# Transposed attention scores from a PE transpose of (maximum − score), in place of a second score product

**Trace summary.** One profiled execution on the slowest core, in us unless ns is written; L12 is line 12 of the kernel. 1 busy time (PEld: TensorE's weight loads), 2 busy tenths in 40 slices (PEclk: granted clock), 3 DMA queues, 4 the chain that ended last, 5 costly groups with the idle time before them and its releaser, 6 DMA issues. The chain is left out here.

```text
span 1105.3 us, 22651 instructions; the slowest of 8 cores (1099.9 to 1105.3 us)
## 1 busy us (share of the span) xinstructions
PE 1007.4 (91%) x7548; PEld 872.8 (79%) x7548; DVE 784.8 (71%) x1561; ACT 790.6 (72%) x2524; POOL 663.5 (60%) x816
## 2 busy tenths in 40 slices
PE   4599999999999999889998999999999998878698
PEld 3388888989898999788888889898989888844443
DVE  4354976787778778776787678867877788766654
ACT  3359787869787888577965888788878876543343
POOL 2242585958586858574867558776876777581000
PEclk9579999999999999889998999999999999889899
DMA  3133132204220432012310432042213221000000
GB/s 90 31 81 67 34 85 74 65 10 97 58 51 9 99 76 53 7 38 69 73 34 2 97 84 53 12 95 55 55 27 89 62 49 39 11 20 1 5 6 10
DMA packets 39490, 54.52 MB, mean 49 GB/s; under 512 B 11280, under 2 KB 29136, under 8 KB 39248
## 3 DMA queue, kind: packets, MB, share of 16 engines
q1 hardware_dynamic: 39216, 52.78, 20.5%
q10 hardware_dynamic: 160, 0.30, 0.1%
HBM read 5.85 MB, written 1.05 MB: 6 GB/s over the span
## 5 line engine op out<-in xcount | busy, mean ns | idle before, releaser
L1207 PE MATMUL bank<-kv_part,pick 128*128 128x256 f32 x1536 | 257.8, 304 | 5.5 <-DVE k_selected L1377 4.7
L1207 PEld LDWEIGHTS bank<-kv_part,pick 128*128 128x128 f32 x1536 | 210.6, 194 | 16.9 <-issue 6.8
L1186 PEld LDWEIGHTS bank<-v_block_mean,prob_t 128*128 128x128 f32 x1536 | 190.8, 194 | 8.9 <-issue 4.7
L1186 PE MATMUL bank<-v_block_mean,prob_t 128*128 128x34 f32 x1536 | 194.4, 272 | 2.8 <-ACT prob_t L969 1.6
L1458 DVE TENSOR_REDUCE o_tok<-v_prod 128x128 f32<-128x512 f32 (+2 forms) x120 | 113.1, 949 | 71.6 <-POOL v_prod L467 56.7
L452 POOL TENSOR_TENSOR v_prod<-v_sel,exps 128x512 f32<-128x512 f32 x128 | 134.8, 1053 | 32.0 <-DVE o_tok L1458 17.1
L813 POOL TENSOR_TENSOR v_prod<-tok_queries,tok_keys 128x256 f32<-128x256 f32 (+1 forms) x64 | 102.1, 1608 | 77.8 <-DVE exps L1417 64.3
L1364 DVE TENSOR_REDUCE c_scores<-bank 128x2 f32<-128x512 f32 (+1 forms) x192 | 131.7, 686 | 19.7 <-PE bank L1137 14.7
L1377 DVE TENSOR_TENSOR k_selected<-bank,tok_queries 128x256 f32<-128x256 f32 x256 | 104.3, 418 | 58.3 <-ACT v_sel L879 58.0
L879 ACT ACTIVATE v_sel<-bank 128x256 f32<-128x256 f32 x256 | 103.5, 404 | 50.6 <-PE bank L1207 48.9
L977 ACT ACTIVATE pick<-bank 128x512 fp32r<-128x512 f32 x192 | 119.3, 621 | 8.2 <-PE bank L1172 1.6
(11 more groups left out here) (280 smaller groups left out, 2290.2 us busy)
## 6 DMA issues: line engine op xcount, KB each, us to landing
q_stack<-q_parts SPq DMA_DIRECT2D x256, 128.0 KB, 2.3
k_stack<-k_part SPq DMA_DIRECT2D x256, 32.0 KB, 1.9
prev_keys<-tok_keys SPq DMA_DIRECT2D x32, 63.5 KB
prev_values<-tok_values_gates SPq DMA_DIRECT2D x32, 63.5 KB
w_in<-attn_w SPq DMA_DIRECT2D x4, 396.0 KB, 3.7
q_parts<-moe_w SPq DMA_DIRECT2D x1, 1024.0 KB, 6.1
conv_w_raw<-conv_w SPq DMA_DIRECT2D x2, 288.0 KB, 4.9
tokens_dram<-tokens SPq DMA_DIRECT2D x2, 256.0 KB, 2.0
```

The costliest lines, as they stand in the source:

```text
L1186: last = mm(PV[:, i * VW:(i + 1) * VW], prob_t[k % 2][:, tile_cols(f * len(tiles) + i)], vc[g][:, f, head, :], start=f == 0, stop=f == nk - 1)
L1207: last = mm(GA[n % 2][:, t * 2 * GD:(t + 1) * 2 * GD], pick[k % 2][:, tile_cols(f * len(tiles) + j - tiles[0])], cols, start=f == 0 and a ...
```

**Timings so far.**

- time, median of 3: 1112.29 us (1108.69 to 1114.64)
- profiled execution, span of the slowest core: 1105.3 us
- PE busy: 1007.4 us, 91%
- PE weight loads busy: 872.8 us, 79%
- DVE busy: 784.8 us, 71%
- ACT busy: 790.6 us, 72%
- POOL busy: 663.5 us, 60%
- attention stage: about 60 to 955 us

**Computes.**

```python
kc = kb.mean(3)                                   # key blocks
sc = jnp.einsum('bhsd,bhnd->bhsn', q, kc) * scale
pc = msoftmax(sc, cmask)                          # softmax over key blocks
oc = jnp.einsum('bhsn,bhnd->bhsd', pc, vc)        # compressed output
sel_scores = jnp.where(not_own, pc, -1.0)
top_idx = jax.lax.top_k(sel_scores, NSEL - 1)[1]  # one more block besides the own one
...                                               # attention over the selected blocks
of = jnp.einsum('bhsk,bhskd->bhsd', pf, sv)
...                                               # window attention, gates, output product
```

**Change tried.** ACT or DVE now writes `below` = maximum − score into SBUF, query on the partitions, and PE transposes it (`turn`, four 128x128 float32 transposes in each unit). Units of 4 tiles have the differences made by DVE (one operation of 128x512 behind the maximum), units of 2 tiles by ACT (two operations of 128x256, with the maximum as bias). `scores_t`, the splitting of the maximum (`max_parts`), the transposed masks and the rounded identities are gone. The exponential and the mark take a negative scale. The scores of the next unit now wait for `below_ready` instead of `max_ready`, and on ACT `below_max` stands earlier in the step than `max_parts` did. One layer-norm buffer now shares its place with `h`.

```diff
+                def below_max(gi, g, k):
+                    head, tiles, nk = unit(k)
+                    if nk == 1:
+                        return
                     act.wait_ge(m["max_ready"], gi * UNITS + k + 1)
-                    copy(high[:, js, head], c_sc[g][:, 0, js, head]).then_inc(m["high_max"], 1)
-                    act.wait_ge(m["high_max"], gi * UNITS + k + 1)
-                    for j in tiles:
-                        last = nc.scalar.activation(low[:, j, head:head + 1], c_sc[g][:, 0, j, head:head + 1], ACT.Identity,
-                                                    bias=high[:, j, head:head + 1].bitcast(F32), scale=-1.0)
-                    last.then_inc(m["low_max"], 1)
+                    if gi * UNITS + k >= 2:
+                        act.wait_ge(m["turned"], gi * UNITS + k - 1)
+                    for i, j in enumerate(tiles):
+                        cols = slice(i * nk * P, (i + 1) * nk * P)
+                        last = nc.scalar.activation(below[k % 2][:, cols], SC[:, cols], ACT.Identity,
+                                                    bias=c_sc[g][:, 0, j, head:head + 1], scale=-1.0)
+                    last.then_inc(m["below_ready"], 1)
...
-                    nc.scalar.activation(hot_t[k % 2][:], ST[:, :], ACT.Relu, bias=1.0, scale=STEEP).then_inc(m["hot_ready"], 1)
+                    nc.scalar.activation(hot_t[k % 2][:], ST[:, :], ACT.Relu, bias=1.0, scale=-STEEP).then_inc(m["hot_ready"], 1)
...
-                    nc.scalar.activation(prob_t[k % 2][:], ST[:, :], ACT.Exp, scale=SCALE).then_inc(m["prob_ready"], 1)
+                    nc.scalar.activation(prob_t[k % 2][:], ST[:, :], ACT.Exp, scale=-SCALE).then_inc(m["prob_ready"], 1)
...
                     if three:
                         keep_selected(*three, 0)
+                    if k < UNITS:
+                        below_max(gi, gi % GROUPS, k)
                     if two:
                         keep_compressed(*two)
                         pick_first(*two)
                     if three:
                         keep_selected(*three, 1)
-                    if k < UNITS:
-                        max_parts(gi, gi % GROUPS, k)
...
                     if u0 + k:
-                        pe.wait_ge(m["max_ready"], u0 + k)
+                        pe.wait_ge(m["below_ready"], u0 + k)
...
-                def scores_t(gi, g, k, follows):
+                def turn(gi, g, k, follows):
...
-                    pe.wait_ge(m["low_max"], u0 + k + 1)
+                    pe.wait_ge(m["below_ready"], u0 + k + 1)
                     for f in range(nk):
-                        mm(ST[:, f * w:(f + 1) * w], ks[:, head, tile_cols(f)], qs[:, head, tiles[0] * P:(tiles[-1] + 1) * P],
-                           start=f == 0, stop=False)
-                    mm(ST[:, (nk - 1) * w:nk * w], st.ident_bf[:], st.mask_t[nk - 1][:].unsqueeze(1).to_broadcast([P, len(tiles), P]),
-                       start=False, stop=False)
-                    by_half = ST[:, 0:nk * w].rearrange("p (f n) -> p f n", f=nk)
-                    for part, ident in zip(max_part[g], (st.minus_ident_r, st.ident_r)):
-                        for i, j in enumerate(tiles):
-                            last = mm(by_half[:, :, i * P:(i + 1) * P], part[:, j, head:head + 1].to_broadcast([P, P]),
-                                      ident[:].unsqueeze(1).to_broadcast([P, nk, P]), start=False,
-                                      stop=part is max_part[g][1] and i == len(tiles) - 1)
-                    last.then_inc(m["scored_t"], 1)
+                        for i in range(len(tiles)):
+                            last = nc.tensor.transpose(ST[:, f * w + i * P:f * w + (i + 1) * P],
+                                                       below[k % 2][:, tile_cols(i * nk + f)], st.ident_f[:])
+                    last.then_inc(m["turned"], 1)
...
                     v.tensor_reduce(top, sc, X_AXIS, ALU.max).then_inc(m["max_ready"], 1)
+                    if nk == 2:
+                        return
+                    dve.wait_ge(m["max_ready"], u0 + k + 1)
+                    if u0 + k >= 2:
+                        dve.wait_ge(m["turned"], u0 + k - 1)
+                    tt(below[k % 2][:].rearrange("p (t n) -> p t n", t=T), spread(top, nk * P), sc, ALU.subtract).then_inc(m["below_ready"], 1)
```

More of the change, by code:

```diff
@@ L113, with __init__ @@
 class LnBuffers:
-    def __init__(self, sb, tag):
+    def __init__(self, sb, tag, squares=None):
         self.stat = sb(f"ln_stat_{tag}", [P, TILES], F32)
@@ L122, in __init__ @@
             self.xg = sb(f"ln_gained_{tag}", [P, TILES, D], F32)
-        self.hn = sb(f"ln_normed_{tag}", [P, TILES, D], F32)
+        self.hn = sb(f"ln_normed_{tag}", [P, TILES, D], F32) if squares is None else squares
 ROWS1, ROWS2, ROWS3 = 20, 19, 17
@@ L156, in conv_phase @@
         made = sem("constants_step")
-        rounded = sem("identity_rounded")
         rows_clear = sem("expert_rows_cleared")
@@ L246, in _ @@
                 select(st.mask[1][:], ALU.is_gt, NEG, 0, [[-1, P]], 1)
[L247 to L251, removed]
                 step(g.memset(st.first[:], -1.0))
@@ L271, in _ @@
                 act.wait_ge(made, 2)
-                nc.scalar.activation(st.ident_r[:], st.ident_f[:], ACT.Copy).then_inc(rounded, 1)
-                nc.scalar.activation(st.minus_ident_r[:], st.ident_f[:], ACT.Copy, scale=-1.0).then_inc(rounded, 1)
                 def image_signs(b):
@@ L302, in _ @@
                                          ps_t[b][:, :].rearrange("p (r m d) -> p m r d", m=HALVES, d=D), ACT.Copy).then_inc(t_copied, 1)
-                act.wait_ge(rounded, 2)
             @block.tensor
@@ L494, in attention_phase @@
         ln_gb = st.ln_gb
-        ln = LnBuffers(sb, "attn")
         h = st.h
+        ln = LnBuffers(sb, "attn", squares=h)
         hs = st.hs
@@ L513, in attention_phase @@
         vc = [sb(f"v_block_mean{i}", [P, HALVES, GH, VW], F32) for i in range(GROUPS)]
+        below = [sb(f"below_max{i}", [P, CHUNK], F32) for i in range(2)]
         hot_t = [sb(f"hot_t{i}", [P, CHUNK], BF16) for i in range(2)]
@@ L522, in attention_phase @@
         c_sc = [sb(f"c_scores{i}", [P, 2, TILES, GH], F32) for i in range(GROUPS)]
-        max_part = [[sb(f"max{i}_part{part}", [P, TILES, GH], F32R) for part in range(2)] for i in range(GROUPS)]
         f_sc = [sb(f"f_scores{i}", [P, TILES, GH, 2 * BLK], F32) for i in range(GROUPS)]
@@ L549, in attention_phase @@
         names = """w_split w_split2 ln_step var_ready rstd_ready h_ready
-            centred gained qk_split tok_copied k_low v_low scored max_ready high_max low_max
+            centred gained qk_split tok_copied k_low v_low scored max_ready below_ready
             hot_ready first_done pick_ready gathered sel_copied k_prod_ready k_sel_ready
-            scored_t prob_ready cmp_done cmp_copied local_prod local_ready c_step ex_in ex_out gate_in_ready
+            turned prob_ready cmp_done cmp_copied local_prod local_ready c_step ex_in ex_out gate_in_ready
             den_ready share_step v_weighed v_prod_ready o_ready y_added vc_step vc_ready prev_moved
@@ L688, in stack @@
                         if units_before:
-                            sp.wait_ge(m["scored_t"], gi * UNITS - UNITS + (head + 1) * len(UNIT_TILES))
+                            sp.wait_ge(m["scored"], gi * UNITS - UNITS + (head + 1) * len(UNIT_TILES))
                         src = slice(head * DH, (head + 1) * DH)
@@ L716, in moe_weights @@
                     sp.dma_start(w1_in, io["moe_w1"]).then_inc(m["moe_w1_loaded"], 16)
-                    sp.wait_ge(m["scored_t"], GIS * UNITS)
+                    sp.wait_ge(m["scored"], GIS * UNITS)
                     load_tokens(1)
@@ L872, in _ @@
                 pool.wait_ge(m["moe_split2"], 2)
-                pool.wait_ge(m["scored_t"], GIS * UNITS)
+                pool.wait_ge(m["scored"], GIS * UNITS)
                 g_.memset(st.moe.w_rows_t[2 * PART_ROWS:, :, :].bitcast(F32), 0.0)
@@ L961, in hot_keys @@
                         act.wait_ge(m["first_done"], gi * UNITS + k - 1)
-                    nc.scalar.activation(hot_t[k % 2][:], ST[:, :], ACT.Relu, bias=1.0, scale=STEEP).then_inc(m["hot_ready"], 1)
+                    nc.scalar.activation(hot_t[k % 2][:], ST[:, :], ACT.Relu, bias=1.0, scale=-STEEP).then_inc(m["hot_ready"], 1)
                 def probabilities(gi, g, k):
-                    act.wait_ge(m["scored_t"], gi * UNITS + k + 1)
+                    act.wait_ge(m["turned"], gi * UNITS + k + 1)
                     if k >= 2:
                         act.wait_ge(m["cmp_done"], gi * UNITS + k - 1)
-                    nc.scalar.activation(prob_t[k % 2][:], ST[:, :], ACT.Exp, scale=SCALE).then_inc(m["prob_ready"], 1)
+                    nc.scalar.activation(prob_t[k % 2][:], ST[:, :], ACT.Exp, scale=-SCALE).then_inc(m["prob_ready"], 1)
                 def pick_first(gi, g, k):
@@ L1224, in step @@
                     if one:
```

(5 more changed lines are left out.)

**After the run.** New time over old: 1.0113, so slower.

The kernel after the change took 1124.05 us (1119.83 to 1124.84), the one before 1111.19 us beside it: ratio 1.0113, 95% interval 1.0084 to 1.0141. It is slower by 1.1%. The profiled execution spans 1122.5 us on its slowest core.

A forecast was written before the change was run, and what follows sets the result against it. The prediction took PE's instruction stream to bound the attention stage: 1112 us, minus 132 us of PE work, plus 67 us back into waits, gives 1047 us, 8 times in 10 between 1000 and 1092.

The forecast's parts named there:

- The work taken from PE: Attention stage: second score product, 236 us in all, replaced by four float32 transposes a unit, 104 us; PE loses about 132 us.
- All of it on the path that sets the end: Attention stage: all 132 us taken from PE shorten the run, alone giving 1112 - 132 = 980 us.
- Half of the gain back into waits, 67 us: Attention units: with two engines near full and a tight loop, some 0.35 us a unit returns as waits, 67 us.
- PE's time taken at full clock: Attention stage: PE busy 117.0 of a steady 120 us at full clock, the basis for its forecast saving.
- DVE 44 us more, ACT freer: DVE gains 64 differences, 44 us; ACT loses 116.9 us of low parts and the high ones, gains 102 us of reads.
- The loop through the one bank of scores: Next scores wait for maximum and difference: 0.8, 0.69, 0.7 to 0.8 us plus ACT's copy, about 3.3 of 3.7 us.
- The way to the other side that the prediction named: Late DVE or POOL sum delays maximum and difference, costing 0.8 us a unit, 154 us: 1134 us; slower given 0.06.

**Why the prediction was wrong.**

The main cause: PE's time was not there to be gained. The kernel before keeps PE busy for 117.0 of 120 us, and the prediction read from this that PE's stream of instructions bounds the attention, so that every microsecond taken from it lies on the path that sets the end. With PE's part of the change alone, four transposes in place of the second score product and nothing added anywhere, the kernel took 1105.1 us, ratio 0.9935 (0.9911 to 0.9959): 7 us gained where some 132 us of work had been taken away. The other engines pass the units to each other in order: DVE waits for ACT's copies (86 us in that run), ACT for DVE's maximum (74 us), DVE's sums for POOL's products. This chain was nearly as long as PE's stream, though none of these engines was busy for more than 97.3 of the same 120 us: in the steps of that run that stayed at full clock, a step was shorter by 0.16 us, not by the 0.69 that PE was spared, about 24 us on a core. Steps that the lower clock newly touched took about 21 us of that back. Followed back through the trace before the change, the chain lay on PE for 318 of 830 us.

That the kernel became slower, and not just hardly faster, comes from what was added: the differences on DVE and ACT and the waits for them. Against that same run they cost 1.8%, some 20 us.

Point by point:

- **The work taken from PE: right in sum, partly by luck.** Forecast were 1.39 and 1.15 us in a unit of 4 and of 2 tiles for the second score product and 0.54 for the transposes that replace it, 132 us in all. At full clock and without gaps the units of one core show 1.39, 0.94 and 0.39 us, 134 us in all. Two of the three were read or sized too long, and the errors cancel.
- **All of it on the path that sets the end: wrong, and this is the step that failed.** With the transposes alone it gave 7 us for 132. In the kernel after the change, steps that ran at full clock both before and after are shorter by 0.16 us (median of the cores), not 0.69. Conversely, making every transpose twice after the change put 84 us of busy time into PE's transposes and cost 0.9%, about 10 us.
- **Half of the gain back into waits, 67 us: the term was far too small.** With the transposes alone, some 125 of the 132 us did not come back as time; with the whole change all 132 went, and 13 more.
- **PE's time taken at full clock: wrong, not foreseen.** The steady stretch before had a granted clock of 1.00, and the forecast kept it. After the change a core stood at 1.2 GHz for 209 us instead of 102. In one such place PE was idle for 3.2 of 14 us, 1.7 us at most at a time, and the clock then stood at 0.50 for 6.8 us. Steps at full clock before that the low clock touches after are 1.0 to 1.4 us longer, some 44 us on a core in all, twice the 22 us that the other steps gained; with the transposes alone it was 21 us. Here the Trainium skill, "TensorE: Matmul & The Clock Gate", section "A second HAM failure mode: psum-queue depth-cycling", tells of a kernel in which TensorE idles briefly so often between groups of matmuls that its clock swings between half and full rate; the trace agrees. By how much the low clock makes the steps long, and by how much it falls because they were long already, these runs don't separate.
- **Whether transposes lower the clock as a kind of work: more of them raised it.** The Trainium skill, "TensorE: Matmul & The Clock Gate", section "Part 4: PE-mode transpose", says that the full-rate clock doesn't engage for transpose mode, which doesn't count as TensorE being busy in the same way. By that rule the change would lose the clock by its very kind of work, and twice as many transposes would not bring it back. They did: with every transpose made twice, the clock rose from 0.89 to 0.91 on the cores to 0.94 to 0.95. And the four transposes of a unit took 0.36 us to the next product where the granted clock was 1.00 and 0.71 us where it was 0.50 (medians, one core), so they do run at the full rate. The measurement decides.
- **DVE 44 us more, ACT freer: about right in size** (37 us more and 43 us less busy), **wrong in weight.** The differences and their waits, with ACT's relief in the bargain, cost 1.8% (ratio 1.0113 against 0.9935), some 20 us. This is what turned 7 us of gain into 13 of loss. It does not show in the steps at full clock, which are as short as with the transposes alone (0.16 us less than before in both), but in those that the low clock touches: 31 to 44 on a core instead of 18 to 26, and 44 us longer in all instead of 21.
- **The loop through the one bank of scores (scores, maximum, difference, next scores), 3.3 us in a step of 3.7: too short, and its sum has a gap.** The terms that it names make 2.3 us, which leaves 1.0 for ACT's copy ahead, where such a copy takes 0.40 us. It let the maximum start as soon as the scores were there; it starts 1.5 us later on average (one core, 180 units), because DVE is still at the sums and products of other units. Scores, this delay, maximum, hand-over and difference are 0.73 + 1.49 + 0.69 + 0.14 + 0.82 = 3.9 us. The delay is not new: before the change it was 1.84 us, and the loop without hand-over and difference 0.65 + 1.84 + 0.69 = 3.2 us. So the loop grew by 0.7 us, and in 96 of 179 units PE starts the next scores within 0.35 us of being released, against 39 before the change. A run in which the next scores waited only for the maximum did not help: the waiting went from the scores (65.0 to 22.2 us) to the gathers (5.6 to 64.9 us), which wait for ACT's pick. That run took 1148.2 us, part of it through a slower difference of its own.
- **The way to the other side that the prediction named** was a DVE so late that maximum and difference delay the one bank of scores by 0.8 us a unit, more than the saving, with 1134 us. It was given 6 in 100. The direction came true, and the bank's loop did grow, but that 1134 lies near 1124 is luck: the maximum comes no later than before, PE's wait before the scores grew by 50 us and not by 154, and there was hardly a saving to eat.

Two other explanations fell. Making the softmax exponentials earlier on ACT shortened the two steps that had grown most, from 12.1 to 10.8 us, and gained 0.9%; the same move gained 0.8% before the change. And putting ACT's differences back to the end of its step cost 0.6%. Open is how the 1.8% divides between DVE's added work, the longer hold on the one bank of scores, and the clock. That DVE's queue has a part in it is shown by the run with its sums shortened by 66 us: it gained 1.0% after the change and 0.4% before. A run with differences that hold neither the bank nor DVE was not made. The run with the transposes alone leaves ACT its splitting of the maximum, so what a saving on PE and on ACT together would give is not shown either.

**What to carry to other kernels.**

A busy share of 97% does not make an engine the bound: in a pipeline of in-order engines with one or two buffers between them, ask how long the chain over the other engines is when this one costs nothing, and measure it with a run that takes the work away and adds nothing; here that would have shown 7 us for 132. What was taken from the busiest engine came back as gaps, and the clock fell with them: from 0.95 to 0.96 on the cores before to 0.92 to 0.93 with the work on TensorE taken away alone, and to 0.89 to 0.91 with the differences added. So a saving there has to be priced with the clock as well. And an exchange that lengthens the hand-over between engines (scores, maximum, difference, next scores) has to be priced by its loop: here the loop grew from 3.2 to 3.9 us in steps of some 4.5, and PE's wait before the scores from 15.5 to 65.0 us.

**What the runs showed of the hardware.**

- More work on TensorE raised its clock: 768 more transposes, 84 us more in their group, brought the mean granted clock from 0.90 to 0.94, and PE's total busy time rose by only 38 us.
- Four float32 transposes of 128x128 took 0.36 us to the start of the next product at a granted clock of 1.00 (median of 133), and 0.71 us at 0.50 (median of 22).
- A DVE subtraction of 128x512 with both operands in SBUF took 0.69 to 3.05 us; with one of them in PSUM 0.686 to 0.690 us. The mean of the first was 1.01 us (the groups of that run), 20 us over 64 of them. The 25 that took over 0.75 us all began while a GpSimd instruction was under way or just beginning, and ended 0.48 to 0.55 us after one had ended. The Trainium skill, "Advanced Engine Details and Errata", section "GPSIMD Details", says that GpSimd shares an interface with DVE and that the two conflict when the DVE instruction has two SBUF inputs; the trace agrees.
